# Weighting expert outputs where they are made, with the gate carried in the scattered row

### Which function is being tuned?

```python
shared = shared.mean(axis=0)
gates = xf @ rW + rb
topk_vals, topk_idx = jax.lax.top_k(gates, TOP_K)
topk_probs = jax.nn.softmax(topk_vals, axis=-1)
...
w = jnp.sum(topk_probs[:, :, None] * onehot, axis=1)
h = _gelu(jnp.einsum('td,edh->eth', xf, W1) + b1[:, None, :])
y = jnp.einsum('eth,ehd->etd', h, W2) + b2[:, None, :]
moe = jnp.einsum('te,etd->td', w, y)
return (shared + moe).reshape(B, L, D)
```

### Which lines change?

A scattered row has one more word, which holds the token's gate for the slot being scattered (zero in the first layer). The vector engine copies home and gate together. In the second layer it multiplies each expert result by its gate, as an operation of its own after the bias addition. The combination then is two plain additions over a block on the vector engine; GpSimd's part of it is gone. The scatter of the second layer starts after all route steps (45) and not after the places (36), and GpSimd copies the gates into the rows before each of its two passes. The scalar engine's expert loop runs eight tiles per turn, in both layers.

```diff
--- before.py
+++ after.py
@@ -44,7 +44,7 @@
 FC = FF // P
 W1C = FF + FC
 SHARED = 2
-ROW = D + 1
+ROW = D + 2
 PAD_TILES = 24
 DUMP = 2 * TOKENS
 SLOTS = (1, 2)
@@ -240,7 +240,7 @@
         std = [sb(f"std{p}", [P, BT]) for p in range(SET)]
         rstd = [sb(f"rstd{p}", [P, BT]) for p in range(SET)]
         shift = [sb(f"shift{p}", [P, BT]) for p in range(SET)]
-        home = [sb(f"home{p}", [P, 1], I32) for p in range(HOMES)]
+        home = [sb(f"home{p}", [P, 2], I32) for p in range(HOMES)]
 
 
         arena = sb("arena", [P, ARENA])
@@ -378,8 +378,8 @@
         y_stored = [landed(f"y_stored{l}_", "pool", 1, TILE_SET) for l in range(2)]
 
         y_in = [landed(f"y_in{l}_", "sp", SLOTS[l], SET) for l in range(2)]
-        y_step = event("y_step", "pool", SET)
-        y_gated = sem("y_gated")
+        y_step = event("y_step", "dve", SET)
+        y_added, gate_set = event("y_added", "dve"), sem("gate_set")
         x2_turned, x2T_kept = event("x2_turned", "pe", SET), event("x2T_kept", "act", SET)
         out_stored = landed("out_stored", "sp", 1, SET)
 
@@ -669,6 +669,8 @@
 
             pool.wait_ge(av_done.sem, av_done.done(STEPS * QUADS - 1))
             set_homes(0)
+            nc.gpsimd.memset(xa_rows[:, :, D + 1], 0.0).then_inc(gate_set, 1)
+            pool.wait_ge(gate_set, 1)
 
 
             def scatter(l):
@@ -679,6 +681,9 @@
                         set_homes(s)
                     pool.wait_ge(home_set, 1 + s)
                     pool.sem_inc(waited[1], 1)
+                    if l:
+                        nc.gpsimd.tensor_copy(xa_rows[:, :, D + 1], gate[s][:, :]).then_inc(gate_set, 1)
+                        pool.wait_ge(gate_set, 2 + s)
                     for t in range(TILES):
                         nc.gpsimd.indirect_dma_start(xs_d[l], bass.IndirectOffsetOnAxis(pos[s][:, t:t + 1].bitcast(U32), 0),
                                                      xa_rows[:, t, :], None).then_inc(scattered[l].sem, 16)
@@ -720,22 +725,9 @@
             for n in range(TILES):
                 outer_products(n)
 
-            pool.wait_ge(route_step[1], PLACE_STEP[1])
+            pool.wait_ge(route_step[1], ROUTE_STEPS[1])
             scatter(1)
             store_experts(1)
-
-            for g in range(BLOCKS):
-                p = g % SET
-                pool.wait_ge(y_in[1][p].sem, y_in[1][p].done(g // SET))
-                pool.wait_ge(sy_kept.sem, sy_kept.done(max(g, EARLY_SHARED - 1)))
-                pool.wait_ge(normed[3].sem, normed[3].reuse(g))
-                pool.wait_ge(first_normed[3].sem, first_normed[3].reuse(g))
-                pool.sem_inc(waited[1], 1)
-                own = sum_b[p].rearrange("p (t d) -> p t d", d=D)
-                nc.gpsimd.tensor_tensor(own, yg[p][:, 0], gate[0][:, g * BT:(g + 1) * BT].unsqueeze(2).to_broadcast([P, BT, D]),
-                                        ALU.mult).then_inc(y_gated, 1)
-                pool.wait_ge(y_gated, 1 + g)
-                nc.gpsimd.tensor_tensor(sum_b[p], sum_b[p], shared_y[:, g * BLOCK:(g + 1) * BLOCK], ALU.add)                    .then_inc(y_step.sem, 1)
 
         @block.tensor
         def _(pe):
@@ -1201,10 +1193,13 @@
                                                     bias=w1_now[p][:, FF + f:FF + f + 1])
                     last.then_inc(h_out[l].sem, 1)
 
+                rounds, left = divmod(RTILES[l] - 1, HOMES)
                 hidden(0, 0)
-                with act.Fori(0, RTILES[l] // 2) as m:
-                    for k in range(2):
-                        hidden(2 * m + 1 + k, (1 + k) % 2)
+                with act.Fori(0, rounds) as m:
+                    for k in range(1, 1 + HOMES):
+                        hidden(HOMES * m + k, k % 2)
+                for k in range(1, 1 + left):
+                    hidden(HOMES * rounds + k, k % 2)
 
             def gate_exps(l):
 
@@ -1510,9 +1505,15 @@
                     nc.vector.tensor_copy(home[n % HOMES][:, :], xs[k % 2][:, D:ROW].bitcast(I32))
                     nc.vector.tensor_copy(xsT[k % 2], banks[k % 2][:, 0:P]).then_inc(xs_out[l].sem, 1)
 
-                def take_output(j, p, r, e):
+                def take_output(j, p, r, n, e):
                     dve.wait_ge(y_made[l].sem, y_made[l].done(j))
-                    tt(ys[r], banks[4 + p][:, 0:D], b2_s[:, bass.ds(e * D, D)], ALU.add).then_inc(y_ready[l].sem, 1)
+                    b2 = b2_s[:, bass.ds(e * D, D)]
+                    if l:
+                        tt(ys[r], banks[4 + p][:, 0:D], b2, ALU.add).then_inc(y_added.sem, 1)
+                        dve.wait_ge(y_added.sem, y_added.done(j))
+                        ts(ys[r], ys[r], home[n % HOMES][:, 1:2].bitcast(F32), None, ALU.mult).then_inc(y_ready[l].sem, 1)
+                    else:
+                        tt(ys[r], banks[4 + p][:, 0:D], b2, ALU.add).then_inc(y_ready[l].sem, 1)
 
                 es = expert(0)
                 for j in range(2):
@@ -1527,7 +1528,7 @@
                         if not first:
                             dve.wait_ge(y_stored[l][k].sem, y_stored[l][k].reuse(m))
                         take_rows(j + 1, k, TILE_SET * odd + k + 2)
-                        take_output(j - 1, k % 2, k, es[k])
+                        take_output(j - 1, k % 2, k, TILE_SET * odd + k, es[k])
 
                 sets, left = divmod(RTILES[l] - 1, TILE_SET)
                 assert sets % 2
@@ -1538,7 +1539,7 @@
                 tiles(sets, 1, left)
                 last = RTILES[l] - 1
                 dve.wait_ge(y_stored[l][last % TILE_SET].sem, y_stored[l][last % TILE_SET].reuse(last // TILE_SET))
-                take_output(last, last % 2, last % TILE_SET, expert(last)[0])
+                take_output(last, last % 2, last % TILE_SET, last % HOMES, expert(last)[0])
 
             def combine(l, g):
                 n = 1 + 2 * l
@@ -1548,11 +1549,15 @@
                     dve.wait_ge(normed[n].sem, normed[n].reuse(g))
                     dve.wait_ge(y_in[l][p].sem, y_in[l][p].done(g // SET))
                     if l:
+                        given = [yg[p][:, s].rearrange("p t d -> p (t d)") for s in range(2)]
+                        tt(sum_b[p], given[0], shared_y[:, g * BLOCK:(g + 1) * BLOCK], ALU.add).then_inc(y_step.sem, 1)
                         dve.wait_ge(y_step.sem, y_step.done(g))
+                        tt(sum_b[p], sum_b[p], given[1], ALU.add).then_inc(summed[n].sem, 1)
+                        return
                     for t in range(BT):
                         own = sum_b[p][:, t * D:(t + 1) * D]
-                        other = own if l else xa_rows[:, g * BT + t, 0:D]
-                        last = stt(own, yg[p][:, l, t, :], gate[l][:, g * BT + t:g * BT + t + 1], other, ALU.mult, ALU.add)
+                        last = stt(own, yg[p][:, 0, t, :], gate[0][:, g * BT + t:g * BT + t + 1], xa_rows[:, g * BT + t, 0:D],
+                                   ALU.mult, ALU.add)
                     last.then_inc(summed[n].sem, 1)
 
                 def first(b):
```

### Where does the old version spend its time?

The page is one execution under the profiler, slowest core; times in us unless marked ns, Lnnn a source line. Parts: engine busy times, 40 slices in busy tenths (PEclk is TensorE's granted clock), DMA queues, the critical chain, the costliest instruction groups (busy, mean ns, idle before and its releaser), DMA issues.

```text
span 1470.1 us, 30098 instructions
## 1 busy us (share of the span) xinstructions
PE 1227.8 (84%) x9504; PEld 619.3 (42%) x9505; DVE 1046.1 (71%) x1867; ACT 864.9 (59%) x1427; POOL 378.1 (26%) x425
## 2 busy tenths in 40 slices
PE   6289999999999999999983199379997999899990
PEld 4022222222222222222252199245556433689970
DVE  7589999999999999999644055659997411345538
ACT  5158888888888888888872055432224433455543
POOL 5100000000000000000313544156660077344443
PEclk9579999999999999999995599679999899999995
DMA  5300000000000000004172122500000011122233
GB/s 164 116 23 23 22 12 16 23 23 23 24 23 23 14 12 23 23 24 171 59 158 61 49 60 61 199 3 0 1 0 1 2 52 50 42 61 61 64 101 111
DMA packets 54968, 72.68 MB, mean 49 GB/s; under 512 B 8556, under 2 KB 42604, under 8 KB 54360
## 3 DMA queue, kind: packets, MB, share of 16 engines
q1 hardware_dynamic: 45544, 50.12, 10.4%
q0 software_dynamic: 8464, 20.96, 5.3%
q10 hardware_dynamic: 864, 0.26, 0.1%
HBM read 41.66 MB, written 29.34 MB: 48 GB/s over the span
## 4 chain that ended last, share of the span: by engine, by line
PE 58%; ACT 16%; issue 10%; POOL 6%; DVE 6%; DMA 2%; SPq 1%; ACTq 1%; DVEq 0%; POOLq 0%
PE sums L800 14%; ACT xa L1129 11%; PE pair L953 8%; PE pair L770 7%; PE pair L823 7%; PE pair L964 5%; PE pair L1008 4%; PE pair L1042 3%; PE pair L1034 3%; POOL arena L715 3%; POOL sorted_rows L683 2%; DVE arena L1313 2%; ACT arena L1200 1%; ACT o_rows L1083 1%; PE turn L784 1%
## 5 line engine op out<-in xcount | busy, mean ns | idle before, releaser
L1313 DVE TENSOR_REDUCE arena<-pair 128x2 f32<-128x1024 f32 x512 | 610.2, 1220 | 48.6 <-PE pair L770 35.0
L1129 ACT ACTIVATE xa<-pair 128x1024 f32<-128x1024 f32 x512 | 519.8, 1022 | 110.9 <-PE pair L823 103.7
L800 PE MATMUL sums<-xa,arena 128*32 128x256 f32 x4096 | 327.9, 392 | 11.9 <-ACT o_rows L1083 9.5
L770 PE MATMUL pair<-arena 48*128 48x512 bf16 x1024 | 203.4, 395 | 46.9 <-DMA arena<-split_parts 20.4
L1200 ACT ACTIVATE arena<-pair,arena 128x128 f32<-128x128 f32 x440 | 125.8, 368 | 168.5 <-PE pair L953 163.8
L823 PE MATMUL pair<-arena 50*128 50x512 bf16 x1024 | 200.6, 388 | 2.2 <-DVE arena L1313 1.7
L800 PEld LDWEIGHTS sums<-xa,arena 128*32 128x32 f32 x4096 | 80.9, 108 | 155.8 <-issue 145.9
L691 POOL DMA_INDIRECT routed_outputs<-arena,home x110 | 105.7, 961 | 152.0 <-DVE arena L1515 148.5
L613 POOL CAST arena<-arena 128x16 bf16<-128x16 f32 x32 | 6.3, 196 | 510.9 <-DVE arena L1321 510.9
L953 PE MATMUL pair<-arena 128*128 128x128 f32 x880 | 123.4, 285 | 16.5 <-ACT arena L1200 13.5
L823 PEld LDWEIGHTS pair<-arena 50*128 50x128 bf16 x1024 | 49.1, 92 | 198.0 <-issue 119.8
(11 more groups left out here) (210 smaller groups left out, 1302.9 us busy)
## 6 DMA issues: line engine op xcount, KB each, us to landing
arena<-sorted_rows SPq DMA_DIRECT2D x112, 64.5 KB
sorted_rows<-xb POOLq DMA_DIRECT2D x4, 1548.0 KB, 14.2
arena<-split_parts SPq DMA_DIRECT2D x64, 96.0 KB
arena<-routed_outputs SPq DMA_DIRECT2D x24, 256.0 KB, 3.3
w_s<-in_w SPq DMA_DIRECT2D x2, 2064.0 KB, 7.9
arena<-split_parts SPq DMA_DIRECT2D x64, 64.0 KB
w_s<-in_w SPq DMA_DIRECT2D x2, 2048.0 KB, 12.6
split_parts<-xa SPq DMA_DIRECT2D x8, 384.0 KB, 3.7
```

The costliest lines, as they stand in the source:

```text
L770: last = mm(pairs[pair][:, u, :], q_rows[r][at, t, m * P:(m + 1) * P], k_rows[r][at, t, half * BLOCK:(half + 1) * BLOCK], start=True, stop ...
L800: last = mm(sums_bank[VPAD * h:VPAD * (h + 1), cols], v_quad[r][:, kt, h, :], probs[:, (2 * a + t) % 4, u, cols], start=kt == 0 and part = ...
L1129: nc.scalar.activation(probs[:, (2 * a + t) % 4, :, :].rearrange("p u n -> p (u n)"), pairs[score_pair(first, 2 * a + t)][:, :, :].rearran ...
L1313: nc.vector.tensor_reduce(half_max[r][:, m, 2 * t:2 * t + 2, half:half + 1], pairs[pair][:, :, :], AX.X, ALU.max, negate=True)\
```

### How long did it take before?

| what | value |
|---|---|
| time, median of 3 (lowest, highest) | 1470.4 us (1469.16, 1471.51) |
| profiled execution: its own time, its span | 1471.88 us, 1470.1 us |
| busy over the span: PE, DVE, ACT, POOL | 1227.8, 1046.1, 864.9, 378.1 us |
| DVE L1515, the bias addition, over 110 tiles | 32.1 us, 292 ns each |
| DVE L1505, the copy of the first weights, over 112 | 49.7 us, 444 ns each |
| ACT L1200, the GELU of the expert tiles | 125.8 us busy, 168.5 us idle before it, 163.8 us of it ended by PE |
| POOL L683, the scatters of both layers, over 96 | 92.2 us, 960 ns each |
| second layer: first scatter, first load of sorted rows, first turn on PE | at 1173.73, 1257.73, 1263.90 us |
| second layer: first and last expert matmuls begin | at 1265.47 and 1418.57 us |
| the loads of `routed_outputs` begin | at 1423.73 us |

### What happened to the run time?

Run time went down by 0.5%.

The changed kernel takes 1464.06 us (median of 5 runs, 1461.83 to 1466.66) against 1471.51 us for the kernel before (5 runs, 1469.16 to 1472.56). The ratio is 0.995, with a 95% interval from 0.9934 to 0.9967: 0.3% to 0.7% faster, about 7.5 us between the medians. I had forecast 1472 us with the range from 1463.5 to 1479.5, and slower as the likeliest of the three outcomes; the time lies in the range, close to its lower end, and on the other side.

A forecast was written before the change was run, and what follows sets the result against it. TensorE, repeating every 1.90 us, was taken to bound the expert loop and the vector engine the last 40 us. Sum: 1470.4 - 9.3 (tail) + 10 (multiplication) + 0.4 (last output) + 0.7 (scatter) = 1472.2 us, range 1463.5 to 1479.5.

The forecast's parts named there:

- The tail: Final combination: sums no longer wait for GpSimd, blocks at 3.15 us, eighth block near 1452.2; net gain about 9.3 us.
- The multiplication, the step that failed: Second layer's expert loop: 0.34 us more per tile, 0.18 us slack, about 0.16 us exposed; 71 tiles cost about 10 us.
- The term for the last output: End of the second layer's expert loop: the last output comes 0.35 us later, 0.4 in the sum.
- The scalar engine's longer loop: Expert loop: the scalar engine already waited for TensorE at each tile, so its longer loop brings nothing.
- The scatter: Before the second expert loop: scattering waits for gates and copies them twice, about 5.5 us later, 0.7 us exposed.
- The way named as the strongest to the other side: Expert loop: multiplication fits mostly into slack, costing 3 us; the tail's gain wins at 1465 us; faster given 0.27.

### Why the kernel became faster, and why the prediction was wrong

**The main cause.** The time was gained in the combination at the end: from the first load of expert results to the end it took 46.4 us before and 37.7 us after, 8.7 us less. It was gained because GpSimd no longer works ahead of the vector engine and beside it. Before, the vector engine's first sum waited 2.5 us for GpSimd's (1427.65 to 1430.17), three of its eight groups of four gated sums took 4.74, 2.99 and 3.04 us beside GpSimd instead of 1.13, 7.4 us in all, and two operations of the layer norm took 1.02 and 1.03 us instead of 0.31. After, no addition is over 0.69 us. The vector engine's own work per block did not shrink: undisturbed blocks take 3.07 us instead of 2.80, some 2.2 us over eight blocks, which stands against those gains. With GpSimd's part given to the vector engine as more gated sums, and nothing else changed, no group took over 1.14 us, a block took 3.97 us and the stretch 44.0 us: of the gain only 2.4 us were left. The other 6.3 us need the cheap form of the sums, which the gate carried in the row makes possible. Against the gain stands what the multiplication costs in the expert loop: the changed kernel is 3.5 us (medians) to 4.0 us (ratios) slower than the same kernel without the multiplication. That kernel took 1460.58 us, 10.0 us less than the 1470.61 of before.

**The tail.** The prediction put it at 9.3 us: an earlier start, blocks at 3.15 us, the eighth block near 1452.2. The mechanism was right and the size nearly: the stretch from the first load is 8.7 us shorter, and the two additions cost 0.69 us each, as taken from the shared sum's row. That the eighth began at 1451.57 is closer than it deserves, since the whole stretch started 1.3 us earlier than before. Counted from the first load it came after 29.1 us, where the prediction's numbers give 28.5: blocks were shorter than forecast (3.07 us), but between the second and the third the vector engine waited 1.07 us for the scalar engine's standard deviations, and the first block landed 0.3 us later.

**The multiplication, the step that failed.** The prediction said that each tile's extra operation costs about 0.34 us on the vector engine, that 0.18 us of slack takes half, and that about 0.16 us a tile comes onto the path, with the loop's turns about 10 us over 71 tiles. By its own figures that should have been 11.4 us and more (71 times 0.16), so the sum was off too. The operation was sized well (mostly 0.28 to 0.29 us), the path was not. With the multiplication alone taken out the kernel took 1460.58 us instead of 1464.06: 3.5 us. The rows show why, for a tile mid-round. From the bias addition to the end of the row copy it was 1.16 us before, and I added 0.34 to it; after, it was 1.30 us. Of the 1.16 us, some 0.2 was waiting: the home copy did not start when its engine was free, but when TensorE's turn had ended, at 1324.01, and 0.09 us lay empty after the addition. The new operation moved into those gaps, and the 0.14 us that were left there fitted nearly whole into the 0.18 us of slack at the end of the chain. TensorE's loop turns every four tiles, so a round has three distances that do not cross its turn; two of them grew by at most 0.10 us, the third not at all, and TensorE's own stall at the turn gave 0.09 us a round back. Only where the vector engine's own loop turns, every eight tiles, is the full cost paid: 0.38 us, seven times. I had read off the slack at the end of a chain without asking whether every link of it was work. The term for the last output, 0.35 us (0.4 in the sum), was right: from the last bias addition to the first load of results it is 4.25 us, and 3.79 to 3.81 us in the kernels without the multiplication.

**The scalar engine's longer loop.** The prediction said that it brings nothing, because the scalar engine waits for TensorE anyway. With this part alone the kernel took 1468.64 against 1470.61 us, 2.0 us less (interval 0.04% to 0.22%). The distance between tiles across the turn of TensorE's loop fell from 2.71 to 2.63 us, in both layers; 0.08 us over 24 turns is 1.9 us, and the seven tiles at which the vector engine's loop turns gave 0.6 us of it back. In the profiles the two expert loops are 1.6 us shorter in all. That the idle time before the scalar engine's operations was ended by TensorE did not mean that its timing had no way back. How it gets back is not settled: the profile names the scalar engine as what TensorE waited for at the turn, but by the program the matmuls there need only the GELU of two tiles earlier, long done.

**The scatter.** The prediction had 0.7 us exposed from a scatter 5.5 us later. It became 4.4 us later, and none was exposed: the rows now come in after the last shared sum and the first turn starts 0.33 us after it instead of 0.05, but the vector engine's weight copy waited 0.88 us after that sum in both kernels, and the first expert matmul came 1.64 and 1.63 us after it. Still, with the wider rows, the copied gates and the late scatter alone, unused, the kernel took 1472.3 us, 1.7 us more (interval 0.02% to 0.19%); which stage holds that is open.

**The sum.** Of the 8.1 us between the forecast's 1472.2 us and the measurement, 6.9 are the multiplication with the last output (10.4 against 3.5) and 2.0 the scalar engine's loop; the tail, at 8.7 instead of 9.3, goes 0.6 the other way. These make 8.3. The scatter cannot be booked so closely: by the traces its 0.7 us were not exposed, by the run with the preparation alone there were 1.7 us, and that moves the account by 0.7 up or 1.0 down. The three medians of the kernel before (1470.4, 1471.51, 1470.61 us) differ by as much. The way named as the strongest to the other side, that the multiplication fits mostly into slack at a cost of 3 us and leaves 1465 us, is what happened to the multiplication: 3.5 us. That the time came so near to it, 1464.06, is partly luck, as neither the scalar engine's 2.0 us nor the 1.7 us of the preparation were in it.

**The profiles' other difference.** In the profiles the changed kernel is already 4.5 us ahead at the start of the second expert loop. Of that, 1.6 us are there at the first layer's first expert matmul (838.7 against 840.3), and 1.3 us come in the first layer's expert loop (81.4 against 82.7 us), of which 0.6 are its eight turns and most of the rest its head, where TensorE is at half clock. I do not count the 4.5 us as a gain, for kernels that run the same program up to the second expert loop differ there as much: without the multiplication that loop began at 1264.5 us, 3.5 us after the changed kernel's, and with the combination alone changed at 1263.0, 2.4 us before that of the kernel before. The changed kernel's runs spread over 4.8 us, and its profile is the fastest of them.

### What carries over to other kernels?

When an operation is to go into a chain of which the slack is known, lay the chain out link by link: an instruction that starts when another engine's result arrives, and not when its own engine is free, hides slack that the end of the chain does not show. The full price is paid where nothing waits, here at the turn of a loop. Moving an elementwise weight from a serial tail into a loop bounded by another engine pays the difference of two prices: here the cheaper sums are worth 6.3 us against gated sums on the same engine (0.90 us a block), and the loop gives up 3.5 to 4.0. The simpler way should be weighed beside it. With the combination moved to the vector engine alone the kernel took 1466.99 us; with the scalar engine's longer loop added, which alone brought 2.0 us, that is an estimate of 1465.0, within 1 us of the changed kernel. No run shows that kernel.

### What did the runs show of the hardware?

A vector operation with two SBUF tensors as inputs is held up while a GpSimd operation runs. In the kernel before, the group at 1433.68 took 4.74 us instead of 1.13, and ended at 1438.42, just after GpSimd's four operations in a row had ended. Taken one by one, its four operations took 1.01, 1.42, 1.12 and 1.42 us, and each ended 0.15 us after one of GpSimd's four. They did not slow down evenly, each waited for one of them; with GpSimd's part gone from the combination, all such groups took 1.13 to 1.14 us. Timeline of before, GpSimd, the last of the four:

```profile
1437.01 1.26 POOL L738 TENSOR_TENSOR arena<-arena,mixed 128x512 f32<-128x512 f32 x1
```

The Trainium skill, page "SBUF — State Buffer", section "Who interferes with whom", says that a vector instruction with two SBUF inputs contends with a GpSimd instruction that reads SBUF, and that their shared pair of ports is an exclusive lock. By that rule each of the group's operations, the first of which began 0.17 us after a GpSimd operation, can be held up until that one is done, and the trace agrees: the group ends 0.15 us after GpSimd's last operation (1438.27), while that operation took 1.26 us, as long as the same one at 1428.77 when the vector engine was idle.

At the head of each expert loop TensorE is at half clock for some microseconds, and how long differs between profiles. Stretches of the changed kernel, with PEclk the granted clock (0.50 is 1.2 of 2.4 GHz):

```profile
core 0: us, PE busy (x) PEld busy (x) DVE busy (x) ACT busy (x) POOL busy (x), PEclk, DMA share, GB/s
1261.00:1263.00 2.00, 1.99 (x9) 1.89 (x9) 0.29 (x1) 0.00 (x0) 0.00 (x0) 0.50 0.14 33
...
1265.00:1267.00 2.00, 2.00 (x12) 2.00 (x11) 0.36 (x2) 0.99 (x4) 0.00 (x0) 0.50 0.11 26
1267.00:1269.00 2.00, 2.00 (x17) 2.00 (x17) 0.99 (x5) 0.39 (x2) 0.00 (x0) 0.86 0.15 33
```

Ahead of it TensorE had mostly waited: four short matmuls and one turn between 1257.2 and 1261.0. In the kernel before, the first group of eight there took 1.18 us against 2.07, at a granted clock of 0.82 from 1265.5 to 1267, and from 1267 to 1273 the clock was 0.50. How much that moves a run is seen in the first layer's expert loop: in the kernel before, the stretch from 846 to 848 us already had 0.84, in the one with the gates carried but not used the stretch from 847 to 849 still had 0.50, and its loop was 1.2 us longer. Without the multiplication, with the same program as the changed kernel up to there, the first four tile distances of that loop took 11.4 us against 9.8.
